# A new step order for a fused transformer block, and other pairs of batches for its q/k norm

### What does this kernel compute?

```python
def _L0_cond_ref(x, cond_BD, attn_bias, Wqkv, ...):
    ada = (silu(cond_BD) @ Wada.T + bada).reshape(Bs, 1, 6, Cx)
    gamma1, gamma2, scale1, scale2, shift1, shift2 = [ada[:, :, i, :] for i in range(6)]
    def attn(xin):
        q, k, v = split_heads(xin @ Wqkv.T + qkv_bias)
        qn = q / max(norm(q), 1e-12) * sm          # sm = exp(min(scale_mul_log, log 100)), per head
        kn = k / max(norm(k), 1e-12)
        p = softmax(einsum('bhqd,bhkd->bhqk', qn, kn) + attn_bias)
        return merge_heads(einsum('bhqk,bhkd->bhqd', p, v)) @ Wproj.T + bproj
    x = x + attn(_ln(x) * (scale1 + 1.0) + shift1) * gamma1
    h = _gelu_tanh((_ln(x) * (scale2 + 1.0) + shift2) @ Wfc1.T + bfc1)
    return x + (h @ Wfc2.T + bfc2) * gamma2
```

### Which lines change?

Two things change. The groups of the q/k norm become (0), (1), (2,3), (4,5), (6,7), in place of (0), (1,2), (3,4), (5,6), (7). And the five lists get a new order: what batch 0 needs up to its scores comes first on every engine, and the steps behind it stand in another order too. Each list has the same steps as before; no function is edited. The first lines of each list carry the core of the new order:

```diff
-QK_GROUPS = ((0,), (1, 2), (3, 4), (5, 6), (7,))
+QK_GROUPS = ((0,), (1,), (2, 3), (4, 5), (6, 7))
     "PE": """
-        fill:0 ada:0 flip_x:0 fill:1 fill:2 vb:0 qk:0 flip_x:1 fill:3 fill:4 fill:5 fill:6 v:0 qk:1 flip_x:2
-        ada:1 ada:2 v:1 ada:3 fill:7 flip_x:3 qk:2 v:2 qk:3 flip_x:4 ada:4 qk:4 scores:0 scores:1 v:3 fill:8
-        fill:9 fill:10 fill:11 scores:2 scores:3 flip_x:5 values:0 qk:5 values:1 v:4 scores:4 scores:5 values:2
+        ada:0 flip_x:0 fill:0 qk:0 vb:0 flip_x:1 fill:1 fill:2 fill:3 v:0 qk:1 v:1 ada:1 ada:2 fill:4 fill:5
+        flip_x:2 ada:3 flip_x:3 qk:2 scores:0 v:2 qk:3 v:3 fill:6 fill:7 scores:1 flip_x:4 ada:4 qk:4 fill:8
+        flip_x:5 scores:2 scores:3 qk:5 values:0 values:1 fill:9 scores:4 fill:10 v:4 fill:11 scores:5 values:2
...
     "ACT": """
-        modulate1:0 modulate1:1 square:0 read_v:0 modulate1:2 square:1 read_v:1 modulate1:3 hi_k:0 hi_q:0
-        read_v:2 square:2 modulate1:4 square:3 exp:0 p_hi:0 exp:1 p_hi:1 read_v:3 hi_q:1 hi_k:1 hi_k:2 hi_q:2
+        modulate1:0 square:0 modulate1:1 read_v:0 hi_k:0 hi_q:0 square:1 read_v:1 modulate1:2 modulate1:3
+        square:2 exp:0 read_v:2 p_hi:0 hi_k:1 square:3 read_v:3 hi_q:1 modulate1:4 exp:1 p_hi:1 modulate1:5
...
     "DVE": """
-        stats1:0 silu:0 norm1:0 stats1:1 ada:0 bias:0 stats1:2 norm1:1 vb:0 stats1:3 stats1:4 read_qk:0 norm1:2
-        norm1:3 sums:0 norm1:4 norm1:5 norm1:6 read_qk:1 norm1:7 qk_norm:0 sums:1 read_qk:2 lo:0 dup:0 sums:2
-        read_qk:3 ada:1 sums:3 max:0 max:1 read_qk:4 p_lo:0 p_lo:1 max:2 lo:1 max:3 sums:4 lo:2 o:0 p_lo:2
+        silu:0 stats1:0 norm1:0 ada:0 stats1:1 bias:0 stats1:2 norm1:1 stats1:3 read_qk:0 vb:0 norm1:2 sums:0
+        qk_norm:0 norm1:3 read_qk:1 lo:0 dup:0 sums:1 norm1:4 norm1:5 stats1:4 read_qk:2 max:0 sums:2 norm1:6
+        norm1:7 read_qk:3 p_lo:0 sums:3 lo:1 max:1 ada:1 p_lo:1 read_qk:4 max:2 sums:4 max:3 p_lo:2 read_qk:5
...
     "POOL": """
-        rstd1:0 rstd1:1 rstd1:2 rstd1:3 rstd1:4 v_parts:0 v_parts:1 v_parts:2 qk_norm:1 xg1:0 unit:1 xg1:1 xg1:2
-        unit:2 v_parts:3 dup:1 xg1:3 xg1:4 xg1:5 dup:2 xg1:6 qk_norm:2 xg1:7 unit:3 unit:4 v_parts:4 dup:3 dup:4
+        rstd1:0 rstd1:1 rstd1:2 rstd1:3 v_parts:0 v_parts:1 qk_norm:1 rstd1:4 unit:1 v_parts:2 v_parts:3 dup:1
+        qk_norm:2 xg1:0 xg1:1 unit:2 xg1:2 unit:3 xg1:3 dup:2 xg1:4 qk_norm:3 dup:3 unit:4 xg1:5 v_parts:4 xg1:6
...
     "SP": """
-        flip_q:0 flip_k:0 flip_p:0 flip_p:1 flip_q:1 flip_k:1 flip_q:2 flip_p:2 flip_p:3 flip_k:2 flip_p:4
+        flip_q:0 flip_k:0 flip_p:0 flip_k:1 flip_q:1 flip_p:1 flip_p:2 flip_p:3 flip_q:2 flip_p:4 flip_k:2
...
```

More of the change, by code:

```diff
@@ L89 @@
     "PE": """
-        fill:0 ada:0 flip_x:0 fill:1 fill:2 vb:0 qk:0 flip_x:1 fill:3 fill:4 fill:5 fill:6 v:0 qk:1 flip_x:2
-        ada:1 ada:2 v:1 ada:3 fill:7 flip_x:3 qk:2 v:2 qk:3 flip_x:4 ada:4 qk:4 scores:0 scores:1 v:3 fill:8
-        fill:9 fill:10 fill:11 scores:2 scores:3 flip_x:5 values:0 qk:5 values:1 v:4 scores:4 scores:5 values:2
-        values:3 scores:6 flip_x:6 scores:7 qk:6 scores:8 values:4 values:5 flip_o:0 scores:9 proj:0 v:5
-        scores:10 values:6 values:7 scores:11 flip_x1:0 values:8 flip_o:1 scores:12 flip_x:7 values:9 proj:1
@@ L95 @@
[L95 to L109, removed]
@@ L110 @@
-        fc2:63""",
-    "ACT": """
-        modulate1:0 modulate1:1 square:0 read_v:0 modulate1:2 square:1 read_v:1 modulate1:3 hi_k:0 hi_q:0
-        read_v:2 square:2 modulate1:4 square:3 exp:0 p_hi:0 exp:1 p_hi:1 read_v:3 hi_q:1 hi_k:1 hi_k:2 hi_q:2
[L114 to L126, removed]
@@ L127 @@
-    "DVE": """
-        stats1:0 silu:0 norm1:0 stats1:1 ada:0 bias:0 stats1:2 norm1:1 vb:0 stats1:3 stats1:4 read_qk:0 norm1:2
-        norm1:3 sums:0 norm1:4 norm1:5 norm1:6 read_qk:1 norm1:7 qk_norm:0 sums:1 read_qk:2 lo:0 dup:0 sums:2
-        read_qk:3 ada:1 sums:3 max:0 max:1 read_qk:4 p_lo:0 p_lo:1 max:2 lo:1 max:3 sums:4 lo:2 o:0 p_lo:2
[L131 to L138, removed]
@@ new lines @@
+        ada:0 flip_x:0 fill:0 qk:0 vb:0 flip_x:1 fill:1 fill:2 fill:3 v:0 qk:1 v:1 ada:1 ada:2 fill:4 fill:5
+        flip_x:2 ada:3 flip_x:3 qk:2 scores:0 v:2 qk:3 v:3 fill:6 fill:7 scores:1 flip_x:4 ada:4 qk:4 fill:8
+        flip_x:5 scores:2 scores:3 qk:5 values:0 values:1 fill:9 scores:4 fill:10 v:4 fill:11 scores:5 values:2
+        scores:6 values:3 scores:7 flip_x:6 values:4 scores:8 values:5 qk:6 flip_o:0 scores:9 values:6 proj:0
+        scores:10 v:5 values:7 scores:11 flip_x:7 values:8 flip_x1:0 scores:12 values:9 qk:7 flip_o:1 scores:13
@@ new lines @@
+        flip_h2:0 values:10 proj:1 v:6 values:11 scores:14 fc1:0 fc1:1 scores:15 fc1:2 values:12 fc1:3 flip_x1:1
+        values:13 scores:16 flip_o:2 fc1:4 fc1:5 v:7 scores:17 values:14 fc1:6 fc1:7 proj:2 scores:18 values:15
+        fc2:0 fc2:1 fc2:2 fc2:3 flip_h2:1 values:16 scores:19 fc1:8 fc1:9 flip_x1:2 fc1:10 scores:20 fc1:11
+        values:17 fc1:12 fc1:13 flip_o:3 fc1:14 fc2:4 fc2:5 fc2:6 fc2:7 fc1:15 flip_h2:2 proj:3 fc2:8 scores:21
+        scores:22 fc1:16 fc1:17 flip_x1:3 fc2:9 fc1:18 values:18 values:19 fc2:10 fc1:19 fc1:20 fc2:11 values:20
@@ new lines @@
+        fc2:12 fc1:21 flip_h2:3 fc1:22 fc1:23 scores:23 scores:24 fc1:24 flip_o:4 fc1:25 fc1:26 fc2:13 fc2:14
+        values:21 fc1:27 fc2:15 proj:4 scores:25 fc2:16 flip_x1:4 fc1:28 scores:26 fc1:29 fc1:30 fc2:17 fc2:18
+        values:22 fc2:19 values:23 fc2:20 scores:27 flip_h2:4 fc1:31 fc2:21 fc2:22 fc2:23 fc1:32 fc1:33
+        values:24 fc2:24 fc2:25 fc2:26 fc2:27 fc1:34 scores:28 scores:29 flip_o:5 fc1:35 values:25 proj:5 fc2:28
+        fc2:29 fc2:30 flip_x1:5 fc2:31 fc1:36 fc1:37 values:26 fc1:38 fc1:39 scores:30 scores:31 flip_h2:5
@@ new lines @@
+        values:27 fc2:32 fc2:33 fc1:40 fc1:41 values:28 values:29 flip_o:6 fc1:42 fc2:34 fc2:35 fc1:43 proj:6
+        fc2:36 fc2:37 flip_x1:6 fc1:44 fc2:38 fc1:45 fc2:39 fc1:46 fc1:47 values:30 fc2:40 values:31 flip_h2:6
+        fc2:41 fc2:42 fc2:43 fc1:48 flip_o:7 fc1:49 fc2:44 fc2:45 fc2:46 fc2:47 proj:7 fc2:48 fc2:49 fc1:50
+        flip_x1:7 fc1:51 fc2:50 fc1:52 fc2:51 fc1:53 fc2:52 fc1:54 flip_h2:7 fc1:55 fc2:53 fc2:54 fc1:56 fc1:57
+        fc2:55 fc1:58 fc1:59 fc2:56 fc2:57 fc2:58 fc1:60 fc1:61 fc2:59 fc1:62 fc1:63 fc2:60 fc2:61 fc2:62 fc2:63""",
@@ new lines @@
+    "ACT": """
+        modulate1:0 square:0 modulate1:1 read_v:0 hi_k:0 hi_q:0 square:1 read_v:1 modulate1:2 modulate1:3
+        square:2 exp:0 read_v:2 p_hi:0 hi_k:1 square:3 read_v:3 hi_q:1 modulate1:4 exp:1 p_hi:1 modulate1:5
+        square:4 exp:2 p_hi:2 exp:3 hi_q:2 hi_k:2 p_hi:3 square:5 hi_q:3 exp:4 p_hi:4 hi_k:3 exp:5 p_hi:5
+        read_v:4 exp:6 p_hi:6 modulate1:6 hi_q:4 hi_k:4 exp:7 p_hi:7 exp:8 p_hi:8 read_o:0 square:6 exp:9 hi_k:5
+        p_hi:9 hi_q:5 exp:10 read_v:5 p_hi:10 modulate1:7 read_x1:0 exp:11 p_hi:11 exp:12 read_o:1 p_hi:12
+        square:7 modulate2:0 exp:13 p_hi:13 read_v:6 u:0 u:1 exp:14 p_hi:14 exp:15 read_x1:1 u:2 u:3 hi_k:6
+        p_hi:15 read_o:2 hi_q:6 exp:16 u:4 u:5 p_hi:16 u:6 tanh:0 hi_q:7 u:7 exp:17 read_v:7 p_hi:17 exp:18
+        modulate2:1 p_hi:18 tanh:1 u:8 u:9 exp:19 u:10 p_hi:19 u:11 read_x1:2 u:12 u:13 exp:20 tanh:2 u:14
+        read_o:3 p_hi:20 u:15 hi_k:7 modulate2:2 tanh:3 u:16 read_x1:3 u:17 exp:21 u:18 p_hi:21 exp:22 u:19
+        p_hi:22 u:20 u:21 modulate2:3 u:22 u:23 tanh:4 u:24 read_o:4 u:25 exp:23 u:26 p_hi:23 exp:24 p_hi:24
+        tanh:5 u:27 read_x1:4 u:28 exp:25 u:29 p_hi:25 u:30 exp:26 p_hi:26 tanh:6 modulate2:4 u:31 exp:27
+        p_hi:27 u:32 u:33 tanh:7 u:34 read_o:5 u:35 exp:28 p_hi:28 exp:29 read_x1:5 p_hi:29 u:36 u:37 tanh:8
+        u:38 u:39 modulate2:5 exp:30 u:40 u:41 p_hi:30 read_o:6 tanh:9 u:42 exp:31 u:43 p_hi:31 read_x1:6 u:44
+        tanh:10 u:45 u:46 u:47 modulate2:6 tanh:11 read_o:7 gelu:48 gelu:49 gelu:50 read_x1:7 gelu:51 gelu:52
+        gelu:53 gelu:54 modulate2:7 gelu:55 gelu:56 gelu:57 gelu:58 gelu:59 gelu:60 gelu:61 gelu:62 gelu:63""",
@@ new lines @@
+    "DVE": """
+        silu:0 stats1:0 norm1:0 ada:0 stats1:1 bias:0 stats1:2 norm1:1 stats1:3 read_qk:0 vb:0 norm1:2 sums:0
+        qk_norm:0 norm1:3 read_qk:1 lo:0 dup:0 sums:1 norm1:4 norm1:5 stats1:4 read_qk:2 max:0 sums:2 norm1:6
+        norm1:7 read_qk:3 p_lo:0 sums:3 lo:1 max:1 ada:1 p_lo:1 read_qk:4 max:2 sums:4 max:3 p_lo:2 read_qk:5
+        o:0 max:4 lo:2 p_lo:3 sums:5 max:5 p_lo:4 lo:3 max:6 p_lo:5 o:1 max:7 p_lo:6 o_div:0 max:8 lo:4 o:2
+        p_lo:7 read_qk:6 max:9 p_lo:8 sums:6 max:10 p_lo:9 lo:5 o:3 x1:0 o_div:1 p_lo:10 max:11 max:12 stats2:0
+        o:4 p_lo:11 norm2:0 read_qk:7 max:13 p_lo:12 sums:7 x1:1 p_lo:13 max:14 o:5 max:15 o_div:2 p_lo:14 o:6
+        max:16 p_lo:15 u_in:0 lo:6 max:17 p_lo:16 stats2:1 hid:0 max:18 o:7 norm2:1 p_lo:17 x1:2 u_in:1 max:19
+        p_lo:18 o_div:3 hid:1 max:20 stats2:2 u_in:2 o:8 p_lo:19 norm2:2 hid:2 out:0 p_lo:20 x1:3 u_in:3 max:21
+        max:22 stats2:3 hid:3 o:9 p_lo:21 norm2:3 o_div:4 p_lo:22 u_in:4 lo:7 max:23 max:24 u_in:5 hid:4 o:10
```

(18 more changed lines are left out.)

### What did one profiled run look like?

How to read it: one execution, slowest core, us unless ns; L and a number is a source line. 1 busy time by engine, 2 the same in 40 slices (tenths; PEclk the granted TensorE clock), 3 DMA queues, 4 the chain that set the end, 5 groups by cost and what they waited for, 6 DMA issues and landing times.

```text
span 165.2 us, 3941 instructions
## 1 busy us (share of the span) xinstructions
PE 148.0 (90%) x1223; PEld 114.6 (69%) x1223; DVE 132.1 (80%) x504; ACT 115.0 (70%) x328; POOL 76.1 (46%) x138
## 2 busy tenths in 40 slices
PE   7969996998649987899879899999999999999991
PEld 2725854554324464648768789888999999999991
DVE  2259999779988699999999999999999999722101
ACT  3014345199688768999998988998789796544540
POOL 3115545889788428945986315343304405311000
PEclk9999999999995699999999999999999999999999
DMA  4999921506999399679749755399854616100001
GB/s 140 302 376 426 421 93 24 103 6 126 175 190 145 62 190 188 133 64 192 134 64 169 151 36 127 63 107 187 119 95 78 124 39 127 36 19 13 8 30 32
DMA packets 54900, 21.12 MB, mean 128 GB/s; under 512 B 51040, under 2 KB 53472, under 8 KB 54368
## 3 DMA queue, kind: packets, MB, share of 16 engines
q1 hardware_dynamic: 54880, 20.88, 60.1%
HBM read 7.24 MB, written 1.05 MB: 50 GB/s over the span
## 4 chain that ended last, share of the span: by engine, by line
PE 51%; DVE 29%; DMA 7%; ACT 5%; issue 3%; SPq 3%; POOL 0%; DVEq 0%; ACTq 0%
PE ps_f L921 17%; PE ps_f1a L906 8%; PE ps_f1b L906 8%; DVE ps_u L690 5%; DMA xn<-x_tok_dram 5%; PE ps_qk L828 4%; PE ps_misc L777 3%; DVE p L696 3%; PE ps_f1a L880 3%; PE ps_u L848 3%; DMA pT<-p 2%; DVE qk L649 2%; DVE ss L654 2%; DVE nmax L690 2%; PE ps_f1b L774 2%
## 5 line engine op out<-in xcount | busy, mean ns | idle before, releaser
L516 ACT ACTIVATE ps_u<-ps_u,nmax 128x128 f32<-128x128 f32 x128 | 36.0, 360 | 6.7 <-DVE nmax L690 6.3
L921 PE MATMUL ps_f<-hidT,wfc 128*128 128x128 f32 x256 | 34.9, 279 | 0.1
L690 DVE CUSTOM_DVE_ANT_0 ps_u<-ps_u,sm 128x128 f32<-128x128 f32 x128 | 33.0, 319 | 0.6 <-PE ps_u L848 0.5
L921 PEld LDWEIGHTS ps_f<-hidT,wfc 128*128 128x128 f32 x256 | 31.2, 192 | 0.8 <-issue 0.2
L696 DVE TENSOR_TENSOR p<-ps_u,p 128x512 f16<-128x512 f32 x32 | 21.7, 680 | 1.3 <-ACT p L523 1.3
L464 POOL TENSOR_TENSOR u_sq<-u 128x512 f32<-128x512 f32 x12 | 12.7, 1060 | 20.5 <-ACT u L552 20.5
L906 PE MATMUL ps_f1a<-h2T,wfc 128*128 128x128 f32 x128 | 20.4, 282 | 0.8 <-ACT u L552 0.6
L906 PE MATMUL ps_f1b<-h2T,wfc 128*128 128x128 f32 x128 | 20.2, 280 | 0.1
L523 ACT CAST p<-ps_u 128x512 f16<-128x512 f32 x32 | 19.6, 619 | 0.4
L828 PE MATMUL ps_qk<-wqkv,h1T 128*128 128x512 f32 x32 | 16.7, 648 | 2.9 <-ACT h1T L481 1.5
L774 PE MATMUL ps_f1b<-filler 128*128 128x512 bf16 x66 | 18.8, 403 | 0.0
(11 more groups left out here) (115 smaller groups left out, 300.6 us busy)
## 6 DMA issues: line engine op xcount, KB each, us to landing
wfc<-w_fc_dram SPq DMA_DIRECT2D x2, 1024.0 KB, 14.0
wada<-w_ada_dram SPq DMA_DIRECT2D x1, 1024.0 KB, 9.1
xT<-x_T_dram SPq DMA_DIRECT2D x1, 1024.0 KB, 11.2
out_dram<-outT SPq DMA_DIRECT2D x8, 128.0 KB, 2.3
wqkv<-w_qkv_dram SPq DMA_DIRECT2D x1, 768.0 KB, 6.3
xn<-x_tok_dram SPq DMA_DIRECT2D x3, 256.0 KB, 7.4
wada<-w_ada_dram SPq DMA_DIRECT2D x1, 512.0 KB, 3.9
pT<-p SPq DMA_TRANSPOSE x32, 3.3
```

What stands on the lines that cost most here:

```text
L516: last = nc.scalar.activation(sc, sc, ACT.Exp, scale=-1.0, bias=nmax[:, i % 2, h:h + 1])
L690: last = nc.vector.tensor_tensor_reduce(out=sc, in0=sc, in1=mask, scale=-1.0, scalar=F32_MAX, op0=ALU.add, op1=ALU.min, accum_out=nmax[:, ...
L921: last = nc.tensor.matmul(ps_f2[:, c * S:(c + 1) * S], wfc2[:, m, c * P:(c + 1) * P], hidT[:, b % 2, m], start=(m == 0 and c == 0), stop=( ...
```

### What were the times without the change?

| what | before |
|---|---|
| time, median of 3 (lowest to highest) | 166.37 us (166.23 to 166.62) |
| the profiled execution: own time, span of its trace | 167.0 us, 165.2 us |
| granted TensorE clock, mean of the span | 0.979 |
| TensorE (PE) busy | 148.0 us, 90% |
| VectorE (DVE) busy | 132.1 us, 80% |
| ScalarE (ACT) busy | 115.0 us, 70% |
| GpSimd (POOL) busy | 76.1 us, 46% |
| chain that ended last | PE 51%, DVE 29%, DMA 7%, ACT 5% |

### Did it help?

Run time went up by 1.9%.

The changed kernel took 169.26 us (median of 4, 168.84 to 170.71) against 166.5 us before, a ratio of 1.0189 with a 95% interval of 1.0142 to 1.0236: slower by 1.4 to 2.4%, where faster was forecast. Timed a second time, beside its variants, its 12 executions ran from 165.17 to 170.96 us with a median of 169.44, against 166.16 for the kernel before.

What follows compares the result with a forecast made beforehand. After one latency chain to the first scores, VectorE was taken as the limit to about 90 us, with TensorE full behind. 166.4 - 2.1 = 164.3 us, range 161.8 to 167.0; chances 0.65 faster, 0.08 same, 0.27 slower.

Steps and rivals of the forecast that it cites:

- The q/k norm of batch 0 starts sooner since other batches' steps leave its way: Front of the kernel, on VectorE: batch 0's split about 3.5 us sooner, first scores at about 28.3 instead of 31.79.
- A little over half of that, 2.1 us, is kept to the end: Whole kernel: of a 3.5 us earlier start, 2.1 us stays, as steps now put behind hold it back in part.
- Shares of idle time: VectorE between 20 and 60 us: only 5.8 us idle to take the displaced steps, which bounds the gain.
- Batch 1, alone in its norm, comes sooner: Scores of batch 1, at 44.67 us after a 1.44 us wait: some us earlier, no longer waiting for batch 2.
- The clock may fall a second time or for longer: TensorE's clock, 0.83 at 40 to 60 us: some 2 us lost; about 167.5 us with late batches 6 and 7.
- Batches 6 and 7 in one norm come late: Norm of batches 6 and 7: some 2 us lost; together with the clock's loss, about 167.5 us.

### Why was the prediction wrong?

The main cause, as far as the runs show it: the new order let TensorE's granted clock fall more often in the first 61 us. In the profiled executions it stood at half (1.2 of 2.4 GHz) from 9.5 to 12.9, from 23.1 to 26.6 and from 53.9 to 60.7 us, against once before, from 49.4 to 56.3 us. Taking nothing but the twelve filler steps out of the kernel before, in its old order, lowered its mean clock to 0.92 to 0.96 and cost 2.6 us (169.92 against 167.34 us). Adding four filler steps to the front of the changed kernel cut its excess over the kernel before from 2.8 and 3.3 us in two timings to 1.3 us. An estimate from these medians puts 1.5 to 2 of the 3 us down to the clock. The executions of one kernel spread by up to 5.8 us, so this share is not firm.

A second part stays when the clock does not fall. With twelve more filler steps the changed kernel took 168.17 us at mean clocks of 0.979 to 1.00, and the kernel before with seven more took 166.87 us at 0.986 to 1.00, in the same job: 1.3 us for the order, the pairs and five more filler steps. One thing that goes with long executions is seen in the traces and was not tested. In four profiled executions of the changed kernel and its variants, of 169.51 to 170.89 us, a 128x32 operation of VectorE at 28.4 to 28.7 us lasted 1.00 to 1.09 us, beside an operation of GpSimd of 1.06 us; in two of 166.85 and 167.05 us VectorE reached it at 29.8 us, after GpSimd's, and it lasted 0.18 us. The remaining one, of 169.38 us, had the short operation and the long waits for TensorE. So with the wait for the product of batch 2 out of the way VectorE can run into GpSimd instead.

Point by point:

- *The q/k norm of batch 0 starts sooner since other batches' steps leave its way.* Right, and more than forecast: the split was 4.9 us earlier and the first scores 4.6 us, where 3.5 us were forecast for both.
- *A little over half of that, 2.1 us, is kept to the end.* This is the step that failed. Nothing of it was kept: the time rose by 2.8 us. The second scores unit started at 32.78 us for 32.85 before; later units had a lead again (1.6 us at the ninth), and the tenth was 1.8 us behind. For the second unit the trace shows why: the lists put the v products of batches 2 and 3, the q/k product of batch 3 and two filler steps between the first and second scores on TensorE, and on VectorE the second maximum comes behind a read, two sums, two normalizations, a subtraction for the first unit and a split. The work that was moved out of the way was put directly behind one unit. (In the units behind it the loss is that of the clock and the waits below.) Shares of idle time (5.8 us between 20 and 60 us) said how much could be gained at most, not that any of it would be; after the change VectorE was idle 6.1 us there.
- *Batch 1, alone in its norm, comes sooner.* Right: its first scores stood at 43.04 for 44.67 us. But batch 2 is now normalized with batch 3 and no longer with batch 1. Its parts were ready for the transposes at 46.3 us for 43.6 before, and its k then took 5.1 us from issue to landing, not 3.3: it landed at 55.3 us, not 50.6. TensorE stood idle for 2.74 us ahead of its scores, and the clock was low from 53.9 us.
- *The clock may fall a second time or for longer.* This was named as the strongest way to a slower time, at 167.5 us, and it is what happened, larger than sized and in other places: two of the three low stretches lie ahead of 27 us, where the forecast did not look, though the change took filler steps out of just that part (one ahead of the first q/k product in place of three, six ahead of the first scores in place of eight). The product of batch 2 took 3.05 us for 1.88, and that of batch 6 3.54 us for 3.01; VectorE waited 1.54 and 2.06 us for them and 1.64 us for the late scores. Set against the waits that went away, VectorE's waits between 24 and 64 us grew from 5.0 to 6.3 us; it lagged by 2.0 us at 92 us. In the second profiled execution of the changed kernel (169.70 us) the waits for q/k products were 1.1 us and VectorE was busy 2.8 us longer instead.
- *Batches 6 and 7 in one norm come late.* The split of batch 6 was 7.5 us later (84.41 for 76.94), and no wait of VectorE of over 0.4 us appears between 64 and 100 us. No cost of it was seen there. The new order with the old pairs was not run; the new pairs in the old order took 174.2 us against 166.16 us, where the norm of two batches ran on GpSimd ahead of what batch 1 waited for.

TensorE: Matmul & The Clock Gate in the Trainium skill, section What's actually happening, names two clock states and says that activity is what releases the slow one, and that the moment of change differs between runs of one kernel. The traces agree on all three: inside every stretch the granted clock is 1.0 or 0.5 of 2.4 GHz, taking matmuls out lowered it, and the changed kernel's low stretches began at 9.5 and 23.1 us in one execution and at 8.4 and 35.8 us in another.

Two more runs speak against reading everything from the clock. The changed kernel with twelve more filler steps and the k transpose of batch 2 issued earlier had a mean clock of 0.978 to 0.99 and still took 170.95 us against 166.16 us: filler matmuls queued behind a late landing, and VectorE waited 3.40 us. And seven more filler steps in the kernel before, with which the low stretch at 49 us was gone, gained nothing (166.87 against 167.03 us).

### What carries over to other kernels?

When a reorder moves work out of a critical chain, follow the second and third unit and not just the first: a lead that is paid with the same engine's work directly behind it is no lead. Count what the reorder takes from TensorE where it has little to do, filler matmuls included, since an engine with slack can set the pace of the limiting one when its clock halves. A filler in the list behind a step that itself waits does not fill that wait; it runs after it and delays the step behind. And where executions of one kernel spread by some 3%, profile more than one of each kind before naming a cause: here two executions of equal length lost their time in different ways.

### What did the runs show of the hardware that was not expected?

- One and the same kernel scatters widely, in part with the clock that it happens to get: the changed one from 165.17 us (mean clock 0.99) to 170.96 us (0.95) over 12 executions, the kernel before from 165.47 to 169.41 us over 53.
- The low stretch at 23.1 us came although TensorE had hardly been idle: from 19.3 us its row holds 16 ada matmuls (1.85 us of busy time), two filler steps (1.02 us), a transpose step and more ada matmuls, with one gap of 0.31 us. A busy row did not foretell the clock.
- An operation of VectorE can last as long as one of GpSimd that runs beside it: a 128x32 operation of VectorE took 1.06 us at 28.42 us, where one of GpSimd ran from 28.39 us for 1.06 us, and 0.18 us where GpSimd's was over or nearly so. Four traces show it, with 1.00 to 1.09 us. VectorE's busy time was 134.8 us in that trace and 132.0 us in the other one of the same kernel.
- A DMA transpose occupies the issuing queue for 1.23 to 1.34 us as a rule, and lands 3.0 to 3.4 us after its issue, but in every trace some took over 4 us to land, up to 5.8 us (5.09 us for k of batch 2 in the changed kernel, 4.57 us for p of unit 4 in the kernel before), at other units in each execution. What delays those was not found out.
